# Sparse attention on one core: the second eight of each tile's top 32 are taken out of the candidates by GpSimd, and ScalarE compares three tiles of four

**Profiler page.** One profiled execution on the slowest core, in us unless ns is written; L12 is line 12 of the kernel. 1 busy time (PEld: TensorE's weight loads), 2 busy tenths in 40 slices (PEclk: granted clock), 3 DMA queues, 4 the chain that ended last, 5 costly groups with the idle time before them and its releaser, 6 DMA issues. The chain is left out here.

```text
span 3107.6 us, 67900 instructions
## 1 busy us (share of the span) xinstructions
PE 2532.3 (81%) x18774; PEld 1650.4 (53%) x18775; DVE 2635.3 (85%) x19297; ACT 1733.3 (56%) x2250; POOL 1676.1 (54%) x2652
## 2 busy tenths in 40 slices
PE   7846888888888888888888888863472999999998
PEld 4522444444444444444444444432362999999998
DVE  5748999999999999999999999967563777777774
ACT  2215888887878888888888788851120222222222
POOL 1006777778787878787878787840062111111121
PEclk9977999999999999999999999995675999999999
DMA  6962121211211211212112112102233222222221
GB/s 184 264 186 67 39 68 30 53 53 31 68 39 30 68 39 40 59 39 56 42 39 68 30 43 63 30 1 56 71 131 115 66 65 55 71 55 58 67 45 17
DMA packets 132583, 202.25 MB, mean 65 GB/s; under 512 B 24112, under 2 KB 99120, under 8 KB 129136
## 3 DMA queue, kind: packets, MB, share of 16 engines
q1 hardware_dynamic: 108048, 167.65, 20.0%
q0 software_dynamic: 17920, 29.52, 4.5%
q10 hardware_dynamic: 6240, 0.79, 0.2%
HBM read 130.48 MB, written 69.50 MB: 64 GB/s over the span
## 5 line engine op out<-in xcount | busy, mean ns | idle before, releaser
L596 DVE MAX8 a_cand<-a_sc 128x8 f32<-128x43 f32 (+1 forms) x12288 | 1602.6, 194 | 48.4 <-ACT a_sc L535 48.3
L702 POOL TENSOR_SCALAR a_side<-a_sc,a_top 128x1024 bf16<-128x1024 f32 x256 | 729.2, 2848 | 0.0
L535 ACT COPY a_sc<-a_ps_s 128x1024 f32<-128x1024 f32 x512 | 516.7, 1009 | 162.9 <-PE a_ps_s L437 155.9
L546 ACT ACTIVATE a_pT<-a_ps_e 128x1024 f32<-128x1024 f32 x512 | 521.8, 1019 | 86.1 <-PE a_ps_e L458 71.3
L454 PE MATMUL a_ps_e<-a_floor,a_onesb 128*128 128x256 bf16 x1024 | 283.8, 277 | 284.8 <-issue 145.8
L1461 POOL DMA_INDIRECT out<-e_y,e_xin x80 | 124.1, 1552 | 608.9 <-ACT e_y L1586 564.3
L722 POOL TENSOR_SCALAR a_gone<-a_cand,a_top 128x80 f32<-128x80 f32 x512 | 293.8, 574 | 261.0 <-DVE a_top L630 260.7
L456 PE MATMUL a_ps_e<-a_big,a_side 128*128 128x128 bf16 x4096 | 398.9, 220 | 0.0
L458 PE MATMUL a_ps_e<-a_qs,a_ks 99*128 99x512 bf16 x1024 | 395.0, 386 | 0.0
L528 ACT ACTIVATE a_side<-a_sc,a_next_under 128x1024 bf16<-128x1024 f32 x256 | 295.1, 1153 | 169.7 <-POOL a_next_under L715 169.7
L490 PE MATMUL a_ps_o<-a_pT,a_vs 128*32 128x512 f32 x2048 | 369.5, 603 | 1.1 <-ACT a_pT L546 1.1
(11 more groups left out here) (211 smaller groups left out, 4908.0 us busy)
## 6 DMA issues: line engine op xcount, KB each, us to landing
scr_v<-p_vp SPq DMA_DIRECT2D x32, 512.0 KB, 5.9
a_vs<-scr_v SPq DMA_DIRECT2D x32, 512.0 KB, 5.9
a_mask<-in_mask SPq DMA_DIRECT2D x32, 512.0 KB, 6.8
scr_k<-p_kp SPq DMA_DIRECT2D x96, 128.0 KB, 2.4
a_ks<-scr_k SPq DMA_DIRECT2D x32, 384.0 KB, 4.7
a_qs<-scr_q SPq DMA_DIRECT2D x192, 64.0 KB, 5.2
scr_disp<-a_blank SPq DMA_DIRECT2D x16, 650.0 KB, 8.3
e_xin<-scr_disp SPq DMA_DIRECT2D x40, 260.0 KB, 2.7
```

The lines of the kernel that those rows point to most:

```text
L535: nc.scalar.copy(sc[:, T % SCORES, :], ps_s[:]).then_inc(copied, 1)
L546: nc.scalar.activation(pT[:, 2 * n:2 * n + 2, :].rearrange("p k q -> p (k q)"), ps_e[:], ACT.Exp).then_inc(expd, 1)
L596: ins = nc.vector.max(c[:, 8 + n:8 + n + 7 * CH + 1:CH], sc[:, T % SCORES, pl.cut[n]:pl.cut[n + 1]])
L702: nc.gpsimd.tensor_scalar(side[:, T % SIDES, :], sc[:, T % SCORES, :], top[:, T // TILES % 2, T % TILES, pl.TOPK - 1:pl.TOPK], None, ALU.is_lt
```

**Old kernel.**

| | before |
|---|---|
| median of 3 runs | 3109.03 us (3107.15 to 3109.63) |
| the profiled execution | 3109.36 us |
| its span, first to last instruction | 3107.6 us |
| VectorE busy over the span | 2635.3 us (85%) |
| TensorE matmuls busy | 2532.3 us (81%) |
| ScalarE busy | 1733.3 us (56%) |
| GpSimd busy | 1676.1 us (54%) |
| mean granted TensorE clock | 0.936 |

**Reference program.**

```python
scores = jnp.einsum('bhqd,bhkd->bhqk', q, k) / jnp.asarray(np.sqrt(DK), ...)
scores = jnp.where(mask[:, None] == 0, jnp.asarray(NEG, scores.dtype), scores)
vals, idx = jax.lax.top_k(scores, kk)
p = jax.nn.softmax(vals, axis=-1)
vg = jnp.take_along_axis(v[:, :, None, :, :], idx[..., None], axis=3)
ctx = jnp.einsum('bhqk,bhqkd->bhqd', p, vg)
```

**Change tried.** VectorE drops the second `cull`. GpSimd gets `sink_two`, which takes the second eight out of `cand` in place (compare-and-multiply and add over 48 columns, with the 16th value as the threshold), and VectorE's third round waits for it and comes a step later, the fourth as well. GpSimd's loop does `sink_two` of one tile, `sink` of the tile before, and `to_sides` or `step_under` of the one before that. GpSimd compares one tile of a head's four (OWN = 1) and ScalarE three (REST = 3), so `floor` is 384 columns wide instead of 256. `mark`, `count`, `values`, `exp`, `take_out`, `turn_out` and the end of a head come a step later, `turn_peak` and `shift` stay, and `sc` has seven buffers. In `repair` the sum expected of tile 1 of a head is now that of the tiles that ScalarE compares.

```diff
-    FIRST = 8
-    SCORES = 6
-    HALF = QT // 2
+    FIRST = 9
+    SCORES = 7
+    OWN = 1
+    REST = QT - OWN
...
-                    nc.tensor.matmul(ps_e[:, i * S + HALF * P:(i + 1) * S], onesb[:], floor[:], start=True, stop=False)
+                    nc.tensor.matmul(ps_e[:, i * S + OWN * P:(i + 1) * S], onesb[:], floor[:], start=True, stop=False)
...
-                if 0 <= s - 5 < NT:
-                    count(s - 5)
+                if 0 <= s - 6 < NT:
+                    count(s - 6)
...
-                H, n = head_at(s, 14)
+                H, n = head_at(s, 15)
                 if H is not None and n == 0:
                     turn_out(H)
...
-                if 0 <= s - 4 < NT and (s - 4) % QT >= HALF:
-                    to_sides(s - 4)
+                if 0 <= s - 5 < NT and (s - 5) % QT >= OWN:
+                    to_sides(s - 5)
...
-                        elif p == 2 or p == 4:
-                            cull(T, p // 2 - 1)
-                        elif p == 5:
-                            round_of(T, 2)
-                    if p == 6 and 0 <= s - 2 < NT:
-                        round_of(s - 2, 3)
+                        elif p == 2:
+                            cull(T)
+                    if p == 5 and 0 <= s - 2 < NT:
+                        round_of(s - 2, 2)
+                    if p == 6 and 0 <= s - 3 < NT:
+                        round_of(s - 3, 3)
...
+            def sink_two(T):
+
+
+                src, g = cand[:, T % 4, 8:8 + 2 * CH], gone_two[:, T % 2, :]
+                pool.wait_ge(picked, 2 * T + 2)
+                nc.gpsimd.tensor_scalar(g, src, top[:, T // TILES % 2, T % TILES, 15:16], TAKEN, ALU.is_ge, ALU.mult
+                                        ).then_inc(found_two, 1)
+                pool.wait_ge(found_two, T + 1)
+                nc.gpsimd.tensor_tensor(src, src, g, ALU.add).then_inc(sunk_two, 1)
...
-            for s in range(2, NT + 3):
-                if s - 2 < NT:
-                    sink(s - 2)
-                T = s - 3
-                if T >= 0 and T % QT < HALF:
+            for s in range(NT + 2):
+                if s < NT:
+                    sink_two(s)
+                if 0 <= s - 1 < NT:
+                    sink(s - 1)
+                T = s - 2
+                if T >= 0 and T % QT < OWN:
                     to_sides(T)
                 elif T >= 0:
                     step_under(T)
-                H, n = head_at(s, 4)
+                H, n = head_at(s, 3)
...
-            half = QT // 2
+            half = 1
```

More of the change, by code:

```diff
@@ L308, in attend @@
     PAIRS = KB // 2
-    FIRST = 8
-    SCORES = 6
-    HALF = QT // 2
+    FIRST = 9
+    SCORES = 7
+    OWN = 1
+    REST = QT - OWN
     SIDES = 12
-    END = NT + 14
+    END = NT + 15
     assert pl.TT == pl.ITER and QT == 4 and PAIRS == QT and KB == 8
@@ L326, in attend @@
         onesb = sb("a_onesb", [P, P], BF16)
-        floor = sb("a_floor", [P, HALF * P], BF16)
+        floor = sb("a_floor", [P, REST * P], BF16)
         stack = sb("a_stack", [P, VW])
@@ L335, in attend @@
         gone = sb("a_gone", [P, 2, 8 + NA])
+        gone_two = sb("a_gone_two", [P, 2, 2 * CH])
         left = sb("a_left", [P, 2, 8 + NA])
@@ L371, in attend @@
         sunk = sem("a_sunk")
+        found_two = sem("a_found_two")
+        sunk_two = sem("a_sunk_two")
         gap_set = sem("a_gap_set")
@@ L393, in sided_by @@
         def sided_by(T):
-            by = T % QT // HALF
-            return sided[by], T // QT * HALF + T % HALF + 1
+            h, n = divmod(T, QT)
+            return (sided[0], h * OWN + n + 1) if n < OWN else (sided[1], h * REST + n - OWN + 1)
         def head_at(s, after):
@@ L448, in mark @@
                 if n == 0:
-                    for by in sided:
-                        pe.wait_ge(by, HALF * H + HALF)
+                    pe.wait_ge(sided[0], OWN * (H + 1))
+                    pe.wait_ge(sided[1], REST * (H + 1))
                 for i in range(2):
@@ L523, in to_sides @@
             def to_sides(T):
-                act.wait_ge(under_set, T // QT * HALF + T % HALF + 1)
+                act.wait_ge(under_set, T // QT * REST + T % QT - OWN + 1)
                 if T >= SIDES:
@@ L578, in _ @@
                     exp(H, n)
-                H, n = head_at(s, 13)
+                H, n = head_at(s, 14)
                 if H is not None and n == 0:
                     take_out(H)
-                I, i = divmod(s - 5, TILES)
+                I, i = divmod(s - 6, TILES)
                 if i == TILES - 1 and 0 <= I < pl.ITER:
@@ L605, in pick @@
                 else:
-                    dve.wait_ge(culled, 2 * T + 1)
+                    dve.wait_ge(culled, T + 1)
                 nc.vector.max(top[:, T // TILES % 2, T % TILES, 8 * r:8 * r + 8], cand[:, T % 4, 8:8 + (r + 1) * CH]
@@ L612, in best_of_rest, with cull @@
                 nc.vector.max(c[:, 0:8], c[:, 8 + NA:NC]).then_inc(rested, 1)
-            def cull(T, r):
-                m = top[:, T // TILES % 2, T % TILES, 8 * r:8 * r + 8]
-                dve.wait_ge(picked, 2 * T + r + 1)
-                c = cand[:, T % 4, 8:8 + (r + 1) * CH]
+            def cull(T):
+                m = top[:, T // TILES % 2, T % TILES, 0:8]
+                dve.wait_ge(picked, 2 * T + 1)
+                c = cand[:, T % 4, 8:8 + CH]
                 nc.vector.match_replace(c, m, c, TAKEN).then_inc(culled, 1)
@@ L624, in round_of @@
                     dve.wait_ge(rested, T + 1)
-                    dve.wait_ge(culled, 2 * T + 2)
+                    dve.wait_ge(sunk_two, T + 1)
                     src = cand[:, T % 4, 0:8 + NA]
@@ L647, in _ @@
                     dve.wait_ge(copied, s + 1)
-                H, n = head_at(s, 15)
+                H, n = head_at(s, 16)
                 for p in range(SLOTS):
@@ L706, in step_under @@
             def step_under(T):
-                n = T // QT * HALF + T % HALF + 1
+                n = T // QT * REST + T % QT - OWN + 1
                 pool.wait_ge(topped[1], T + 1)
```

**Effect.** Run time went down by 1.0%.

| | before | after |
|---|---|---|
| median | 3109.33 us, 4 runs (3107.15 to 3109.88) | 3077.62 us, 4 runs (3076.82 to 3080.78) |
| ratio | | 0.9898 (0.9886 to 0.9909) |
| profiled execution | 3109.36 us | 3078.07 us |

The change makes the kernel faster by 31.7 us, one per cent. The forecast was 62; the time lies inside the range. Where it went can be read from three points of the trace: the pace of the attention, the beginning of the repair, and the end of the repair.

What follows compares the result with a forecast made beforehand. VectorE set the pace at 14.16 us for four tiles; afterwards the TensorE-ScalarE loop would, at 13.67, above VectorE's 13.48 and GpSimd's 13.47. So 3109.4 - 63 + 1 (end) = 3047 us, range 3023 to 3089.

Steps and rivals of the forecast that it cites:

- VectorE, 13.48: Attention stage: VectorE's work for four tiles falls from 14.16 to 13.48 us, the second cull saving 0.17 a tile.
- GpSimd, 13.47: Attention stage: GpSimd's work for four tiles, 12.24 less one comparison, plus a step_under and four sink_two pairs, 13.47 us.
- The new pair: GpSimd's sink_two on 48 columns: compare-and-multiply 0.48 us and add 0.30, with gaps 0.84 us a pair.
- small operations lie above the straight line: GpSimd's 48-column prices: straight lines give 0.47 and 0.29 us, so 0.48 and 0.30 were taken.
- The loop, 13.67: Attention stage: TensorE and ScalarE waiting on each other through single score buffers take 13.67 us for four tiles, the largest bound.
- The chain of four legs: TensorE and ScalarE alternating between mark and copy over two steps: 3.34 + 3.04 + 4.25 + 3.04 = 13.67 us.
- The stage, 1750 us: Attention stage: distance from first to last chunk maximum, 128 x 13.67 = 1750 us.
- The signs looked for: Attention profile: VectorE 1 to 2% idle, its waits ended by ScalarE's copies; GpSimd's wait for round 2 nearly gone.
- The repair stage keeps its six tiles as far as the arithmetic goes: Repair stage: still six tiles computed again, though equal 16th and 17th values of a row would flag one more.
- the fourth rival: Repair stage: a tie flags one more tile, costing 15.5 us, total 3063 us; chance 0.07.
- Rival 2's rule: Elementwise work belongs on VectorE, GpSimd being about 2x slower; so GpSimd becomes the bound, 3067 to 3093 us; chance 0.19.

Runs made afterwards that it cites:

- e5_both_shorter: Changed kernel with one-instruction step_under, count matmuls left out for fourteen tiles of sixteen, and no sums comparison in the repair: 2907.02 us.
- e4_few_counts: Changed kernel with count's matmuls left out for fourteen tiles of sixteen and no comparison of sums in the repair: 2927.88 us, ratio 0.9407.
- e3: Changed kernel with step_under in one instruction instead of two and no comparison of sums in the repair: 2936.64 us, ratio 0.9435.
- e6: Changed kernel with the floor matmul over all 512 columns, zeros for the tile GpSimd compares: 3103.87 us in one execution.
- e9_gap_two_out_later: Changed kernel with turn_out, invert, normalise and shift a step later, and step_under's first instruction shared by tiles 2 and 3 of a head: 3056.99 us.
- e10_cull_twice: Changed kernel with VectorE's second cull back in place of sink_two and done twice in a row with the same values: 3301.67 us, ratio 1.0614.
- e2_own_two: Changed kernel with GpSimd comparing two tiles of four as before the change, sink_two kept: 3312.27 us, ratio 1.0641.
- e1_cull_back: Changed kernel with VectorE doing the second cull again and sink_two not called: 3127.42 us, ratio 1.0047.

**Why the prediction was right and wrong.**

- **VectorE, 13.48.** Right in kind, 0.05 too high: with nothing else in its way (`e5_both_shorter`) its row of work is 13.43. The removed cull was 0.17 in the timeline and is worth (14.16 - 13.43) / 4 = 0.18.
- **GpSimd, 13.47.** Too low by 0.1 to 0.13: 13.57 from the kernel after less its wait, 13.60 where it bound (`e4_few_counts`). The new pair, an interpolation between 1 and 80 columns, held (0.469 and 0.285 against 0.48 and 0.30). The remark that small operations lie above the straight line did not: both measured values are on or just under it (0.47 and 0.29). What was mis-sized are terms around the pair. The sum starts from 14.16 - 1.92, and the waits view counts as wait all of the idle time behind a `step_under`. But 0.09 of it is there without any wait: in the kernel after, the next comparison starts 0.40 after L719, which takes 0.31. Two `step_under` of a group were followed so before, and are now: 0.18 more. The comparison behind the last instruction of the row maxima (L754, now L768) comes 0.13 later than before:

```profile
1199.86 0.20 POOL L754 TENSOR_TENSOR a_peak<-a_rest,a_peak 128x4 bf16<-128x4 f32 x1
1200.03 0.57 POOL L722 TENSOR_SCALAR a_gone<-a_cand,a_top 128x80 f32<-128x80 f32 x1
```

```profile
1205.97 0.21 POOL L768 TENSOR_TENSOR a_peak<-a_rest,a_peak 128x4 bf16<-128x4 f32 x1
1206.27 0.47 POOL L727 TENSOR_SCALAR a_gone_two<-a_cand,a_top 128x48 f32<-128x48 f32 x1
```

Against that the pairs take 4 x 0.02 less than forecast, and so do the first instructions of `sink`. The added `step_under`, forecast at 0.29 behind its first instruction, took 0.26, as it is the one that a cast follows, and the comparison that went had taken 2.80, not 2.83; these two cancel. So 13.47 + 0.18 + 0.13 - 0.08 - 0.08 = 13.62.
- **The loop, 13.67.** Measured 13.65, and it is what binds (`e3` and `e6`). The chain of four legs, each read from starts in the trace before the change, was within 0.04 in every leg. It still held at 13.49 in `e9_gap_two_out_later`. It was also luck that it was enough: GpSimd's true sum lay 0.05 under it. Had the loop been 0.1 shorter, the forecast would have been missed by GpSimd's error.
- **The stage, 1750 us.** 1747.2.
- **The signs looked for.** VectorE is idle for 1%, as forecast. The waits were to end on copies, and none does: all 12.6 us of idle time stand before `invert`, which waits for `turn_out`. The forecast had the loop right and the place wrong at which VectorE meets it. The sign as I had put it did not tell the loop from GpSimd, and `e3_short_under` was needed. GpSimd's wait was to be nearly gone, and is; but a loop at 13.67 over 13.47 would have left 0.2 us of it in each group, some 19 us, not 7.8. That was the first sign that GpSimd's sum was off.
- **The step that failed** is "The repair stage keeps its six tiles as far as the arithmetic goes". It went on to name the way in which a tile more would be flagged, an equal 16th and 17th (`e10_cull_twice` bears it out), and the fourth rival priced one such tile at 15.5 us, which was right (15.6). But it took one tile with a chance of 0.07; two came, 31.8 us. One of the two, from the tile that ScalarE compares now, was not considered at all: I treated GpSimd's and ScalarE's comparison as the same function and only checked the constant of the sum. With this term the forecast would have been 3047 + 31.8 = 3078.8, against 3077.62.
- **Rival 2's rule.** The Trainium skill, GPSIMD Engine Reference, section Engine selection, would leave elementwise work on VectorE. The traces show both sides of it: the pair costs GpSimd 0.82 us where VectorE paid 0.18, and the attention still became 65 us shorter, since GpSimd had 1.92 us to spare in a group and got a 2.85 us comparison taken away. Without that (`e2_own_two`) the rule is right: GpSimd binds, and the stretch is 181 us longer.

**What to carry to other kernels.**

When an exact operation is replaced by one that differs only on ties or at a threshold, and the kernel has a fallback for such rows, count the fallback as a term of the sum and not as a tail risk: here a tile costs 15.6 us, as much as 0.12 us in every group of four. When several engines end within two per cent of each other, an edit of one alone measures as nothing, and that says nothing against it; sum each engine's own row of work, and try the edits together (0 and 0 made 20 us). An engine that is busy for 1299.90 of 1300 us can still be waiting, by 0.06 us in 13.49, where its instructions overlap; from the end of what it waits for to its own start is the better sign. In a loop of two engines through single buffers, a chain of starts read leg by leg forecasts the pace better than the busy times of either (TensorE 88%, ScalarE 90% here, and yet they bind).

**What was not expected of the hardware.**

- A match-and-replace takes out one element for each value, not every equal one (`e10_cull_twice`: a second one with the same values changes what is flagged, eight tiles against seven). The Trainium skill, Vector Engine (DVE) Microarchitecture Reference, section The match/index hardware and the swap-based sort pattern, says that any streamed element equal to a needle is replaced. The runs speak against that: by it the second cull would be without effect. The evidence is that one tile more, not a look at the values.
- On GpSimd, what follows a short instruction depends on it. Behind the add (0.285 us) the next starts 0.02 to 0.03 before its end; behind `step_under`'s second instruction (0.315), whose operand is a scalar in memory, the next comparison starts 0.09 after its end (1208.47 + 0.31 to 1208.87), though it does not need the result. A cast in that place does overlap (1204.90 to 1205.16). Nor is it the instruction alone: L727 starts 0.30 behind L768 in the kernel after and 0.17 behind it in `e2_own_two` (1203.74 to 1203.91). What decides it was not tested.
- The first instruction of `sink` got shorter without being touched: 574 ns as a mean over the span before, 555 after. In `e1_cull_back`, where it again waits for VectorE, it is 576. Waiting alone is not the cause: `sink_two`'s comparison takes 469 ns after, and 453 in `e3_short_under`, where it is the one that waits. Durations on GpSimd move by 3 to 4% with what stands around them; why stays open.
